# Score products of the first attention in 32-row tiles of the array, with the mask product first

**Profile.** How to read it: one execution, slowest core, us unless ns; L and a number is a source line. 1 busy time by engine, 2 the same in 40 slices (tenths; PEclk the granted TensorE clock), 3 DMA queues, 4 the chain that set the end, 5 groups by cost and what they waited for, 6 DMA issues and landing times. The chain is left out here.

```text
span 2095.3 us, 41239 instructions
## 1 busy us (share of the span) xinstructions
PE 1946.8 (93%) x12023; PEld 1370.6 (65%) x12025; DVE 1428.6 (68%) x3426; ACT 1099.6 (52%) x2016; POOL 548.4 (26%) x597
## 2 busy tenths in 40 slices
PE   5999999999999999964989877999999999999996
PEld 3566665656666665543855545888888888877885
DVE  6777788887788877648944434666666666666655
ACT  2656556665555566531333334555566555665562
POOL 2222222222222222203700003333333333333311
PEclk9999999999999999966999997999999999999998
DMA  2340000000000000202632220000000000000000
GB/s 68 97 112 21 20 20 20 20 19 16 20 20 20 20 20 18 83 0 82 206 90 66 64 76 27 11 13 13 11 10 10 10 10 10 10 10 10 10 5 11
DMA packets 86465, 72.22 MB, mean 34 GB/s; under 512 B 10128, under 2 KB 72720, under 8 KB 86160
## 3 DMA queue, kind: packets, MB, share of 16 engines
q1 hardware_dynamic: 82320, 63.20, 10.7%
q0 software_dynamic: 4096, 8.40, 1.3%
HBM read 33.81 MB, written 20.97 MB: 26 GB/s over the span
## 5 line engine op out<-in xcount | busy, mean ns | idle before, releaser
L467 ACT ACTIVATE probs<-ps_b 128x512 f32<-128x512 f32 (+1 forms) x704 | 382.8, 560 | 330.3 <-PE ps_b L283 324.1
L525 DVE TENSOR_REDUCE neg_max<-ps_a 128x1 f32<-128x512 f32 (+3 forms) x704 | 423.1, 637 | 72.7 <-PE ps_a L274 72.6
L283 PE MATMUL ps_b<-q_pk,k_z 128*128 128x512 f32 (+3 forms) x1024 | 340.7, 385 | 2.1 <-ACT probs L467 2.0
L659 POOL TENSOR_SCALAR_AFFINE_SELECT probs<-probs 128x512 f32<-128x512 f32 x256 | 163.4, 638 | 644.1 <-ACT probs L467 644.1
L271 PE MATMUL ps_a<-k_z,q_pk 128*128 128x512 f32 (+1 forms) x704 | 291.9, 416 | 9.3 <-DMA k_z<-k_pk 6.1
L299 PE MATMUL ps_o<-probs,v_pk 128*32 128x512 f32 (+3 forms) x2048 | 192.8, 449 | 0.0
L271 PEld LDWEIGHTS ps_a<-k_z,q_pk 128*128 128x128 f32 x704 | 134.5, 191 | 86.5 <-DVE neg_max L525 62.3
L283 PEld LDWEIGHTS ps_b<-q_pk,k_z 128*128 128x128 f32 x1024 | 180.6, 197 | 10.2 <-ACT probs L467 5.2
L274 PE MATMUL ps_a<-mask_b,ident_b 128*128 128x128 bf16 (+2 forms) x704 | 179.5, 255 | 0.0
L274 PEld LDWEIGHTS ps_a<-mask_b,ident_b 128*128 128x128 bf16 x704 | 67.7, 96 | 126.6 <-issue 111.7
L1432 PE MATMUL ps<-xn,phi_k 128*128 128x130 f32 x1024 | 118.5, 276 | 0.0
(11 more groups left out here) (285 smaller groups left out, 4235.0 us busy)
## 6 DMA issues: line engine op xcount, KB each, us to landing
k_z<-k_pk SPq DMA_DIRECT2D x256, 64.0 KB, 2.0
x_sorted<-zeros SPq DMA_DIRECT2D x12, 512.0 KB, 5.0
x_in<-x_sorted SPq DMA_DIRECT2D x24, 256.0 KB, 2.8
y_sorted<-y_go SPq DMA_DIRECT2D x24, 256.0 KB, 2.4
w_gu<-in_w_gate SPq DMA_DIRECT2D x16, 256.0 KB, 2.9
w_gu<-in_w_up SPq DMA_DIRECT2D x16, 256.0 KB, 3.2
w_dn<-in_w_down SPq DMA_DIRECT2D x16, 256.0 KB
out<-x_res SPq DMA_DIRECT2D x16, 256.0 KB, 2.3
```

Of the source, the lines that this page charges most:

```text
L283: last = pe.matmul(ps_b[score_bank(B_BANKS, g, u)][:, h * n:(h + 1) * n], k_z[:, g, h0 + h, kb * P:(kb + 1) * P], q_pk[:, g, 0:n], start=( ...
L467: act.activation(probs[:, s % 2, h0:h0 + heads, 0:n], ps_b[score_bank(B_BANKS, g, u)][:, 0:heads * n].rearrange("p (h c) -> p h c", h=head ...
L525: dve.tensor_reduce(neg_max[:, ga % 2, s, h0:h0 + heads], ps_a[score_bank(A_BANKS, ga, u)][:, 0:heads * n].rearrange("p (h c) -> p h c", h ...
L659: pool.affine_select(out=diag, in_=diag, compare_op=ALU.is_ge, fill=0.0, base=0, pattern=[[0, GH], [-1, P]], channel_multiplier=1).then_in ...
```

**Old kernel.**

| what | value |
|---|---|
| time, median of 3 runs | 2096.75 us (2094.87 to 2097.36) |
| span of the profiled execution | 2095.3 us |
| PE (TensorE matmul) busy | 1946.8 us, 93% |
| PEld (weight load) busy | 1370.6 us, 65% |
| DVE (VectorE) busy | 1428.6 us, 68% |
| ACT (ScalarE) busy | 1099.6 us, 52% |
| first score product (line 271), 704 instructions | 291.9 us busy |
| mask product (line 274), 704 instructions | 179.5 us busy |
| second score product (line 283), 1024 instructions | 340.7 us busy |

**Computes.**

```python
q, k, v = (to_heads(q), to_heads(k), to_heads(v))          # (B, 16, 512, 8)
scores = jnp.einsum('bhid,bhjd->bhij', q, k) * attn_scale
scores = jnp.where(j >= i, scores, -jnp.inf)
attn = jax.nn.softmax(scores, axis=-1)
out = jnp.einsum('bhij,bhjd->bhid', attn, v)
```

**Modification.** For a unit of one head, both score products read only the 32 partitions of that head, from `q_pk` as from `k_z`, and so address a tile of 32 rows of the array; units of two and four heads go on over all 128 rows. The mask product now stands ahead of the score product and opens the accumulation. On the maximum side, units of one head take the head two further on (2, 3, 0, 1), so that the two score products of such a unit lie in different rows; VectorE stores each maximum at the place of its head.

```diff
+MAX_TILES = [(s, (h + 2) % GH if n == 1 else h, n) for s, h, n in SCORE_TILES]
...
                     if do_a:
+                        _, a0, _ = MAX_TILES[u]
...
-                        pe.matmul(bank[:, 0:heads * n], q_pk[:, ga, s * P:(s + 1) * P],
-                                  k_z[:, ga, h0:h0 + heads, s * P:SEQ], start=True, stop=False,
-                                  skip_group_check=True)
                         pe.matmul(bank[:, 0:heads * n].rearrange("p (h c) -> p h c", h=heads)[:, :, 0:P],
                                   ident_b[:], mask_b[:].unsqueeze(1).broadcast_to([P, heads, P]),
-                                  start=False, stop=True, skip_group_check=True).then_inc(s_a, 1)
+                                  start=True, stop=False, skip_group_check=True)
+                        rows = slice(SLOT * a0, SLOT * (a0 + 1)) if heads == 1 else slice(0, P)
+                        pe.matmul(bank[:, 0:heads * n], q_pk[rows, ga, s * P:(s + 1) * P],
+                                  k_z[rows, ga, a0:a0 + heads, s * P:SEQ], start=False, stop=True,
+                                  skip_group_check=True).then_inc(s_a, 1)
...
                         kb = NT - 1 - s
+                        rows = slice(SLOT * h0, SLOT * (h0 + 1)) if heads == 1 else slice(0, P)
                         for h in range(heads):
                             last = pe.matmul(ps_b[score_bank(B_BANKS, g, u)][:, h * n:(h + 1) * n],
-                                             k_z[:, g, h0 + h, kb * P:(kb + 1) * P], q_pk[:, g, 0:n],
+                                             k_z[rows, g, h0 + h, kb * P:(kb + 1) * P], q_pk[rows, g, 0:n],
                                              start=(h == 0), stop=(h == heads - 1), skip_group_check=True)
...
-                                _, h0, heads = SCORE_TILES[u]
+                                _, h0, heads = MAX_TILES[u]
                                 wait(dve, s_a, ba, UNIT, UNITS * ga + u + 1, UNITS * STEPS)
```

**Estimate beforehand.** TensorE was taken to bound the first attention. Products side by side save 102 us; tiling changes and later starts leave 31, waits on VectorE's banks 22: 2075 us, range 2030 to 2122.

**Outcome.** The kernel now needs 1.5% more time.

The changed kernel took 2127.72 us (median of 4 runs, 2123.17 to 2130.24) against 2096.86 us before: 1.0146 times the time, with a 95% interval of 1.0134 to 1.0158. It is about 31 us slower.

The account below looks back on a forecast made before the run.

Parts of the forecast that it names:

- priced every product at the full clock: First attention: one-head products of 512 columns take 0.23 us, of 384 about 0.17; no term for a lower clock.
- TensorE sets the pace: First attention: TensorE is busy 198.19 of 200 us, so what a step saves there is saved in the end.
- The two score products run side by side: One-head units: maximum and probability products use different rows, so one product vanishes per unit, 1.6 us a group, 102 in all.
- The price of the changes of tiling: One-head units: two tiling changes around the mask product cost 0.10 us a unit, plus 0.04 for the second product's later start.
- strongest way to the other side: One-head units: both switches cost 0.10 us, units take 0.61 and 0.55, kernel about 2117 us; slower overall had 0.37.
- save 31 us over all 64 groups: One-head units of 512 and 384 columns get 0.09 and 0.03 us shorter, 0.48 us a group, before VectorE waits.
- 65 us with switches nearly free: First attention: if switches between row tilings cost almost nothing, the saving may reach 65 us; no separate chance given.

**Why the prediction was wrong.**

The forecast was 2075 us, 22 us faster, at 52%; the kernel took 2127.72 us, 31 us slower.

**The cause of the outcome.** The granted TensorE clock falls to 1.2 GHz again and again once the one-head score products use 32 rows. Its mean over 700 us of the first attention went from 1.00 to 0.95. With tiles of 64 rows in place of 32, the same pauses and the same order, the mean was 1.00 again and the kernel took 2096.71 us, 31 us less and level with the kernel before. Over 57 of the 64 groups the falls cost 28.6 us (792.8 us with 32-row tiles against 764.2 with 64-row tiles). With both products of a unit in the same 32 rows the clock went down to 0.85, with TensorE busy all the time, and the kernel took 2313.86 us.

**The steps that failed.** There are two. The prediction priced every product at the full clock and put the clock at nothing; that term measured 28.6 us, and it makes the loss. The prediction also took too little for the changes of tiling, told below; that is why even without the falls no gain was left. A gain that it didn't have, from the new order, hides part of both.

**TensorE sets the pace.** Right. VectorE and ScalarE were busy as long as before (1427.8 and 1098.6 us, against 1428.6 and 1099.6), and TensorE was busy for 25.6 us more in a kernel that took 31 us more.

**The two score products run side by side.** Right: they start 0.01 us apart, and putting them in the same rows made a 512 unit 0.23 us longer.

**The price of the changes of tiling.** Too small. The prediction took 0.10 us a unit, from the unit behind probabilities times V, and came to 0.51 us for a unit of one head and 512 columns and 0.45 for one of 384. At the full clock they took 0.58 and 0.53, against 0.60 and 0.48 before. Around each pair of 512 columns stand 0.15 us from the start of the mask product to that of the pair, where 0.04 is usual in full rows, and 0.43 us from there to the next mask product, where one product needs 0.23. This is close to the case that the prediction gave as its strongest way to the other side (0.61 and 0.55). Over 57 groups and without falls of the clock (the kernel with 64-row tiles against the one with full rows, both with the mask first) the tiles cost 4.7 us, where the prediction had them save 31 us over all 64 groups. On the same 57 groups that saving would be 27.6 us, so this term was off by 32 us, a little more than the clock's 28.6. It took the gain away; the clock is what turned no gain into a loss. That the 2117 us of that case came near 2127.72 is in part luck: it has no falls of the clock in it, and no gain from the order. The most that the prediction saw, 65 us with switches nearly free, was not worked out in it; its own terms give 31 us and 0.10 us more for each of eight units in 64 groups, 82 us before waits.

**What the 0.10 us really was.** The prediction read the 0.70 against 0.60 us behind probabilities times V as the price of leaving a tiling. With the mask first and all 128 rows the unit there took 0.60, though the tiling changes there all the same, and the distance from the start of probabilities times V to the unit stayed as it was (0.35 us before, 0.36 then, at 128 columns). By the timeline the 0.10 was the difference between two exposed weight loads, 0.20 us for the score product and 0.10 for the mask product. So moving the mask product is a gain that the prediction didn't have: with the order alone, in full rows, the kernel took 2079.91 us, 16 us less than before. The trace has it at four places in a group, at two of them behind other products than probabilities times V. The run changed the order of mask and score and the order of the heads together; that the mask is the part that counts is read from the timeline, not shown by a run of its own.

**The start.** The prediction counted the saving for all 64 groups. But while only the maximum side works, each tiled product runs alone, and the clock rose later: the projections of 512 columns were still 0.43 us apart at 58 us, where with full rows they were 0.23 apart at 49. This and the pauses around products that run alone put the kernel 8.6 us behind before the steady part began. With 64 rows the clock rose no earlier (66 us, against 60 with 32 rows), so the cause of the late clock stays open.

**What to carry to other kernels.**

Before splitting matmuls into tiles of few rows, count the rows in use at a time: a saving at the full clock is lost if the granted clock falls, so compare the clock of the stretch before and after, and not busy time alone. Keep products of one tiling together, since here a change of tiling there and back cost about as much as one product of 512 columns saves (0.58 us a unit against 0.60); no run here tried longer series of them. And put the product with the cheapest weight load right behind work whose tiling keeps loads from running ahead.

**What was not expected of the hardware.**

The clock fell while TensorE was busy for 11.87 of 12 us, and at 700.00 of 700 us busy it was lowest (0.85), by a profile that models the ends of matmuls. So busy time didn't hold the clock; in the steady part rows in use did: two tiles of 64 rows side by side kept it at 1.00, two of 32 gave 0.95, one of 32 at a time 0.85. The added rows of the 64-row tiles held zeros in the keys, and still counted. The Trainium skill, in "TensorE: Matmul & The Clock Gate", section Part 1, says that the gate sets the clock by how busy the engine has been lately; by that rule alone a TensorE that is busy throughout would keep 2.4 GHz, and these runs differ.
